# A transformer layer whose row maxima are taken ten slots ahead of their use instead of twelve

## The chip, the cores and the metric

The kernel runs on one core of one Trainium2 chip. What is measured is the time of one execution on the device, in microseconds (us). Every run of a changed kernel is set against runs of the kernel before on the same chip.

## What is computed

One layer over 8 batches of 512 tokens with 256 features, all in float32: attention with 32 query heads and 8 key and value heads of 8 features each, then a gated feed-forward part of 1024 hidden features of which, in each group of four, only the two largest by magnitude are kept. Both parts add their input and normalise.

```
q, k, v = x @ Wq.T, x @ Wk.T, x @ Wv.T        # split into heads; q and k rotated (rope)
attn    = softmax(q k^T * HEAD_DIM**-0.5) v
x = layernorm(x + attn @ Wo.T)
h = silu(x @ w_gate) * (x @ w_up)             # then 2 of 4 kept, by magnitude
x = layernorm(x + keep_2_of_4(h) @ w_down)
```

## The kernel before

The work of a batch is cut into 32 slots of two halves, and one step of the program runs 32 slots. In a step, several batches are in hand at once, each at another stage: the next but one is projected ("Z"), the next one is finished in its projection, rotated and sent to the stacks ("A"), its first maxima are taken ("M"), the present one has its scores and values computed ("B"), and the one before is in its feed-forward part ("F"). There are nine steps: an opening step in which batch 0 is prepared, and eight steps with a batch at stage B. I count the latter from 0, so "step 3" is the one from about 437 to 564 us; "middle steps" are steps 1 to 6, which have a batch before them and one after. The order of the work is written out by hand: tables say in which slot and half something happens, and each engine walks through its own program of all slots in order, waiting on counters (semaphores) that the others raise. No engine skips an instruction that waits.

*Scores.* They are computed twice. `max_scores` computes them with queries in rows (lines 586), VectorE takes the maximum over each row (`row_maximum`, line 1017, 128 tiles a batch, four a slot), and the maxima go back into the query stack `q_stack`, so that `key_scores` (line 600), which computes the scores with keys in rows, has each row's maximum taken off already. ScalarE makes the exponentials of those (line 863, two a slot), and `values` (line 616) multiplies them with v. In each half of a slot TensorE does a `burst` of two key tiles and two maxima tiles in turn, then what else the tables put there, then the values.

*The way of the maxima.* The tiles of a batch come in four quarters, `mt0` to `mt3`, of 8 slots each, wanted by the key scores at the beginning of slots 0, 8, 16 and 24. For each quarter: GpSimd splits the 32 maxima of each row in two parts (`split_maxima`, lines 1298 and 1300), TensorE transposes them into the bank `mb` (line 680, the entries `mt` of the table `MB_USES`), ScalarE copies them to `max_T` (line 890), and the sync queue moves them into the stack (`move_maxima`, line 520, two transfers). The maxima of slot s are those that key scores want `LEAD` slots later; with 12, the last 12 slots of a step and the first 20 of the next hold one batch's. A first tile of a batch waits until all reductions of the batch before are done: a pair waits for count `n - 1`, the first for all.

*The bank mb* serves one user at a time, in the order of `MB_USES`: projections (`qkv`), transposes of the rotated queries and keys (`pT`), of outputs (`ott`, `oT`), of normalised features (`xT`) and of maxima (`mt`).

*The feed-forward part* is done by half batches ("units"), each over some 26 slots of its own window. Its hidden features are compared on VectorE, the wins counted on GpSimd (`count_wins`), bounds kept on VectorE (line 1078), the products made on GpSimd (line 1330), and the deviations' inverse on GpSimd too (`inverse_std`, lines 1314 to 1323).

*GpSimd's order in a slot* is: rotation (slots 6, 7, 8), feature splits (slots 10, 12, 14), rest of the input (slot 16), split of maxima, and then the units' work. For slots 4 to 6 of a middle step before the change this gives: split 1, wins (slot 4), inverse deviation (slot 5), first rotation, products (slot 6).

*The opening step* has no keys to score. Until slot 20 it runs the projection, rotation and stacks of batch 0; at the slot where the maxima begin, TensorE first does a filler of 56 matmuls that nobody reads, then each half has a burst of two maxima tiles and five filler matmuls. In this step the projections of the next batch, `qkv0` and `qkv1`, are put three slots later than elsewhere, in slots 21 and 22; they wait for the low part of the input that GpSimd makes (`rest_of_x`, line 409).

Of the kernel before, what the change touches and what calls it, by code (L numbers as in the profile page):

```python
# [35 lines left out]
B, S, D = 8, 512, 256  # L36
# [13 lines left out]
CHUNKS = 3  # L50
SCALE = HD ** -0.5
EPS = 1e-5
LEAD = 12

HALF = S // 2

# [16 lines left out]


MB_USES = [
# [5 lines left out]
]  # L81


# [66 lines left out]
def mb_count(step, name):  # L150

    n = 0
    for stage in "ZAMBF":
        per = sum(1 for _, _, s in MB_USES if s == stage)
        b = step.plus(LAG[stage])
        n = n + (b.count(per, 0) if step.r is not None else per * min(max(b.first, 0), B))
    here = 0
    for _, use, stage in MB_USES:
        if step.plus(LAG[stage]).real:
            here += 1  # L160
        if use == name:
            return n + here
    raise KeyError(name)
# [51 lines left out]
def steps():  # L215

    for it in range(-1, B):
        yield Batch(it)
# [9 lines left out]
def layer_kernel(nc, x, xT, wqkv, wo, wg, wu, wd, ident, cos, sin, out):  # L228
    nc.disable_value_cache = True
    with ExitStack() as ctx:  # L230
# [67 lines left out]
        def gu_in(r):  # L298

            return prob[:, 4 * r:4 * r + 4, :].rearrange("p n t -> p (n t)").rearrange("p (k f m) -> p k f m", k=KC, f=8)  # L300
# [194 lines left out]
        @block.sync  # L495
        def _(sp):
            sp.dma_start(wqkv_raw[:], wqkv).then_inc(wqkv_in, 16)
            sp.dma_start(xT_sb[:], xT[0]).then_inc(xT_in, 16)
            for dst, src in ((id_f, ident), (cos_sb, cos), (sin_sb, sin)):
                sp.dma_start(dst[:], src).then_inc(early_in, 16)  # L500
            for dst, src in ((wo_sb[:], wo), (gu_in(0), wg), (gu_in(1), wu), (wd_sb[:], wd)):
                sp.dma_start(dst, src).then_inc(weights_in, 16)

            def move_x(unit, store):

                sl = slice(2 * unit.half, 2 * unit.half + 2)
                dram = (out if store else x)[unit.batch.index].rearrange("(t p) d -> p t d", p=P)[:, sl, :]
                if store:
                    sp.wait_ge(ln_done[1], unit.count(2, 2))
                    sp.dma_start(dram, xr[:, sl, :]).then_inc(out_done, 16)  # L510
                else:
                    sp.wait_ge(out_done, unit.count(16, -16))
                    sp.dma_start(xr[:, sl, :], dram).then_inc(x_in, 16)

            def move_maxima(step, b, q):

                sp.wait_ge(mb_read, mb_count(step, f"mt{q}"))
                hf, hh = q // 2, q % 2
                for i in range(PARTS):
                    sp.dma_start(q_stack[b.parity][SCORE_ROWS + i:P:ROWS, 4 * hh:4 * hh + 4, HALF * hf:HALF * hf + HALF].bitcast(F32),  # L520
                                 max_T[16 * i:16 * i + 16, q % 2, :]).then_inc(aug_in[q % 2], 16)

            for step in steps():
                bA, bM, bB, bF = (step.plus(LAG[s]) for s in "AMBF")
                if bF.real:
                    move_x(Unit(bF, 1), False)
                if bB.real:
                    move_maxima(step, bB, 1)
                if bA.plus(1).real:
                    sp.wait_ge(mb_filled, mb_count(step, "qkv3"))  # L530
                    sp.dma_start(xT_sb[:], xT[bA.plus(1).index]).then_inc(xT_in, 16)
                if bA.real:
                    sp.wait_ge(stack_set, 2)
                    sp.wait_ge(pv_done, bA.plus(-2).count(32, 32))
                    if bA.first == 0:

                        send_k(sp, bA, 0)
                        send_q(sp, bA, 0, 1)
                        send_k(sp, bA, 1)
                    else:  # L540
                        for pair in range(2):
                            send_q(sp, bA, 0, pair)
                        for pair in range(2):
                            send_k(sp, bA, pair)
                if bB.real:
                    move_maxima(step, bB, 2)
                if bF.real:
                    move_x(Unit(bF, 0), True)
                if bB.real:
                    move_x(Unit(bB, 0), False)  # L550
                if bA.real:
                    for pair in range(2):
                        send_q(sp, bA, 1, pair)
                if bB.real:
                    move_maxima(step, bB, 3)
                if bM.real:
                    move_maxima(step, bM, 0)
                if bF.real:
                    move_x(Unit(bF, 1), True)
            move_x(LAST, False)  # L560
            move_x(FIRST, True)
            sp.wait_ge(end_ln, 1)
            sp.dma_start(out[B - 1, HALF:HALF + P, :], xr[:, 2, :]).then_inc(out_done, 16)
            sp.wait_ge(out_done, 32 * B + 16)
# [3 lines left out]
        def _(pe):  # L568
# [153 lines left out]
            def burst(step, slot, half):  # L722
# [3 lines left out]
                for i in (2 * half, 2 * half + 1):  # L726
                    if bB.real:
                        key_scores(step, slot, i)
                    if slot < SLOTS - LEAD and bB.real:
                        max_scores(bB, 4 * (slot + LEAD) + i)  # L730
                    if slot >= SLOTS - LEAD and bM.real:
                        max_scores(bM, 4 * (slot + LEAD - SLOTS) + i)

            for step in steps():
# [6 lines left out]
                for slot in range(SLOTS):  # L741
                    if first and slot == SLOTS - LEAD:
                        fill(FILL_WAIT)
                    for half in range(2):
                        burst(step, slot, half)
                        if first and slot >= SLOTS - LEAD:
                            fill(FILL_MAX)
# [519 lines left out]
        def _(pool):  # L1267
# [64 lines left out]
            for step in steps():  # L1332
                bA, bM, bB = (step.plus(LAG[s]) for s in "AMB")
# [23 lines left out]
                for slot in range(SLOTS):  # L1357
                    if bA.real and not first:
                        if slot == ROPE_AT[0]:
                            pool.wait_ge(mb_read, mb_count(step, "qkv3"))  # L1360
                        if slot in ROPE_AT:
                            k = ROPE_AT.index(slot)
                            rotate(pool, nc.gpsimd, ROPE_ORDER[k], rot_step, bA.plus(-1).count(9, 3 * k))
                        if slot == ROPE_AT[-1]:
                            build_v(step, bA)
                        if slot in SPLIT_AT:
                            split(pool, nc.gpsimd, bA, SPLIT_AT.index(slot))
                    if slot == X_REST_AT and step.plus(LAG["Z"]).real and not first:
                        pool.wait_ge(x_high, step.plus(LAG["Z"]).index)
                        rest_of_x()  # L1370
                    if slot == 4 and bB.real:
                        split_maxima(bB, 1, mb_count(step.plus(-1), "mt0"))
                    if slot in (12, 20) and bB.real:
                        split_maxima(bB, slot // 8 + 1, mb_count(step, f"mt{slot // 8}"))
                    if slot == 28 and bM.real:
                        split_maxima(bM, 0, mb_count(step, "mt3") if bB.real else None)
                    for unit, at in units(step, slot):
                        if at in WINS_AT:
                            count_wins(pool, nc.gpsimd, unit, WINS_AT.index(at))
                        if at in SPARSE_AT:  # L1380
                            sparsify(unit, SPARSE_AT.index(at))
                        for norm in range(2):
                            if at == STD_AT[norm]:
                                inverse_std(unit, norm)
                        if at == REST_AT:
                            feature_rest(step, unit)
                        if at == STD_AT[1]:
                            for k in range(2):
                                normalise(pool, nc.gpsimd, unit, 1, k)
# [91 lines left out]
```

## Time and profile before

| | |
|---|---|
| median of 3 runs | 1116.9 us (1113.01 to 1117.34) |
| the profiled execution | 1115.31 us, of which its span is 1113.5 us |
| mean granted TensorE clock in it | 0.986 of full speed |
| busy: TensorE, VectorE, ScalarE, GpSimd | 94%, 82%, 64%, 45% of the span |
| chain of work that ended last | TensorE 61%, ScalarE 18%, VectorE 9%, issue 5%, GpSimd 5% |

In the profile PE is TensorE's matmuls, PEld its weight loads, DVE is VectorE, ACT ScalarE, POOL GpSimd, and SPq the queue from which most transfers are issued. "L680" is line 680 of the kernel. The busy share of TensorE is made with modelled ends of matmuls, so a busy TensorE is not one at its peak; the chain follows each piece of work back to what released it.

### The profile page before, as it was taken

How to read it: one execution, taken by the hardware profiler on the slowest of the kernel's cores; microseconds unless marked ns; L12 is line 12 of the kernel's file. 1: busy time of each engine (PE TensorE's matmuls, PEld its weight loads, DVE VectorE, ACT ScalarE, POOL GpSimd, SP SyncE). 2: the span in 40 equal slices, each digit the busy share in tenths (PEclk: the TensorE clock that was granted, in tenths of full speed). 3: DMA queues.
4: the chain of work that ended last, by engine and by line, in shares of the span. 5: the costliest groups of instructions: out<-in, count | busy, mean ns of one | idle time of the engine just before them, and what ended most of it. 6: DMA issues, size and time to landing. Idle time of an engine off the chain costs nothing.

```text
span 1113.5 us, 19728 instructions
## 1 busy us (share of the span) xinstructions
PE 1043.6 (94%) x7210; PEld 577.3 (52%) x7210; DVE 911.4 (82%) x1831; ACT 709.4 (64%) x1029; POOL 497.1 (45%) x733
## 2 busy tenths in 40 slices
PE   7998999999999999999999999999999989898996
PEld 6643445454555545454555545454554545354575
DVE  3877789798898979889898979889897989988266
ACT  2046677675667767676677767676676757666641
POOL 5413101936157542856246551765237351614325
PEclk8989999999999999999999999999999999899998
DMA  6402300041001300032001400032000500000000
GB/s 201 49 2 41 63 3 11 21 78 16 21 21 24 69 2 22 21 55 40 12 10 36 77 2 21 21 47 47 1 22 8 78 10 21 2 12 12 1 20 19
DMA packets 22384, 34.53 MB, mean 31 GB/s; under 512 B 3600, under 2 KB 12944, under 8 KB 21904
## 3 DMA queue, kind: packets, MB, share of 16 engines
q1 hardware_dynamic: 21904, 32.75, 14.9%
q8 instruction: 57, 0.93, 0.4%
q10 hardware_dynamic: 384, 0.52, 0.2%
q14 instruction: 39, 0.32, 0.1%
HBM read 12.29 MB, written 4.19 MB: 15 GB/s over the span
## 4 chain that ended last, share of the span: by engine, by line
PE 61%; ACT 18%; DVE 9%; issue 5%; POOL 5%; DMA 1%; SPq 1%; ACTq 0%; POOLq 0%; DVEq 0%
PE ps_s L600 18%; ACT prob L863 15%; PE ps_o L616 8%; PE ma L717 8%; PE ma L705 6%; PE ma L706 4%; PE ma L707 4%; DVE row_max L1017 4%; PE ps_m L586 2%; PE ma L691 2%; PE mb L629 2%; PE ma L572 2%; PE mb L674 1%; POOL hid L1330 1%; PE mb L659 1%
## 5 line engine op out<-in xcount | busy, mean ns | idle before, releaser
L1017 DVE TENSOR_REDUCE row_max<-ps_m 128x1 f32<-128x512 f32 x1024 | 661.8, 683 | 126.4 <-PE ps_m L586 124.6
L863 ACT ACTIVATE prob<-ps_s 128x1024 f32<-128x1024 f32 x512 | 525.0, 1025 | 292.7 <-PE ps_s L600 281.8
L600 PE MATMUL ps_s<-q_stack,k_stack 26*128 26x512 f32 x1024 | 272.2, 497 | 40.5 <-ACT prob L863 31.5
L616 PE MATMUL ps_o<-prob,v_aug 128*32 128x512 f32 x2048 | 275.2, 610 | 0.0
L600 PEld LDWEIGHTS ps_s<-q_stack,k_stack 26*128 26x128 f32 x1024 | 107.0, 182 | 324.2 <-ACT prob L863 256.8
L586 PE MATMUL ps_m<-k_stack,q_stack 24*128 24x512 f32 x1024 | 258.6, 497 | 7.7 <-DVE row_max L1017 6.5
L705 PE MATMUL ma<-feat_rest,wgu_sb 128*128 128x256 f32 x472 | 144.6, 306 | 0.1
L706 PE MATMUL ma<-feat_high,wgu_sb 128*128 128x256 f32 x472 | 132.5, 281 | 0.0
L707 PE MATMUL ma<-feat_high,wgu_sb 128*128 128x256 f32 x472 | 132.1, 280 | 0.0
L717 PE MATMUL ma<-wd_sb,hid 128*128 128x256 f32 x448 | 115.4, 395 | 0.0
L586 PEld LDWEIGHTS ps_m<-k_stack,q_stack 24*128 24x128 f32 x1024 | 97.6, 182 | 16.6 <-issue 9.3
L705 PEld LDWEIGHTS ma<-feat_rest,wgu_sb 128*128 128x128 f32 x472 | 88.7, 188 | 29.5 <-DVE hid L1056 16.5
L1330 POOL TENSOR_TENSOR hid<-wins,hid 128x256 f32<-128x256 bf16 x112 | 85.7, 795 | 36.2 <-DVE wins L1078 36.2
L463 POOL TENSOR_TENSOR wins<-beats 128x256 bf16<-128x256 bf16 x28 | 18.8, 671 | 181.5 <-DVE beats L1071 181.5
L717 PEld LDWEIGHTS ma<-wd_sb,hid 128*128 128x128 f32 x448 | 79.3, 189 | 25.1 <-issue 15.7
L707 PEld LDWEIGHTS ma<-feat_high,wgu_sb 128*128 128x128 f32 x472 | 88.9, 188 | 0.0
L706 PEld LDWEIGHTS ma<-feat_high,wgu_sb 128*128 128x128 f32 x472 | 88.9, 188 | 0.0
L1298 POOL CAST max_part<-row_max 128x32 fp32r<-128x32 f32 x32 | 6.7, 209 | 141.2 <-issue 103.5
L616 PEld LDWEIGHTS ps_o<-prob,v_aug 128*32 128x32 f32 x2048 | 40.4, 108 | 56.0 <-issue 55.3
L926 ACT ACTIVATE gate<-ma 128x256 f32<-128x256 f32 x118 | 45.4, 385 | 25.1 <-PE ma L707 25.1
L1053 DVE SCALAR_TENSOR_TENSOR gate<-gate,ma 128x256 f32<-128x256 f32 x118 | 48.5, 411 | 12.7 <-ACT gate L926 12.7
L572 PE MATMUL ma<-filler 128*128 128x256 f32 x338 | 56.1, 309 | 1.3 <-DVE filler L1003 1.3
(175 smaller groups left out, 1214.0 us busy)
## 6 DMA issues: line engine op xcount, KB each, us to landing
q_stack<-feat_hi SPq DMA_DIRECT2D x124, 64.0 KB
xT_sb<-in_xT SPq DMA_DIRECT2D x8, 512.0 KB, 3.7
xr<-in_x SPq DMA_DIRECT2D x16, 256.0 KB, 3.0
q_stack<-feat_lo SPq DMA_DIRECT2D x62, 64.0 KB
out<-xr SPq DMA_DIRECT2D x15, 256.0 KB, 2.2
k_stack<-feat_hi SPq DMA_DIRECT2D x64, 32.0 KB
prob<-in_wg SPq DMA_DIRECT2D x1, 1024.0 KB, 5.8
prob<-in_wu SPq DMA_DIRECT2D x1, 1024.0 KB, 7.9
```

The costliest lines, as they stand in the source:

```text
L572: nc.tensor.matmul(ma[:, 0:HALF], filler[:, 0:P], filler[:, P:P + HALF], start=True, stop=True)
L586: nc.tensor.matmul(ps_m[:, n % M_BANKS, :], q_stack[b.parity][rows, place, qt * P:(qt + 1) * P], k_stack[b.parity][rows, place // 4, :], s ...
L600: mm = nc.tensor.matmul(ps_s[:, n % 2, :], k_stack[b.parity][rows, g // GROUPS, kt * P:(kt + 1) * P], q_stack[b.parity][rows, place:place ...
L616: mm = nc.tensor.matmul(ps_o[32 * at:32 * at + 32, :], v_aug[b.parity][:, kt, g, :], prob[:, (4 * quad + i) % 8, :], start=(quad % 8 == 0) ...
L705: nc.tensor.matmul(out_, w_high, feat_rest[:, kc, :], start=(kc == 0), stop=False)
L706: nc.tensor.matmul(out_, w_rest, feat_high[:, kc, :], start=False, stop=False)
L707: mm = nc.tensor.matmul(out_, w_high, feat_high[:, kc, :], start=False, stop=(kc == KC - 1))
L717: mm = nc.tensor.matmul(ma[:, t * D:(t + 1) * D], hid[:, n, t * P:(t + 1) * P], wd_sb[:, n, :], start=(k == 0), stop=(k == 15))
L863: nc.scalar.activation(prob[:, at:at + 2, :], ps_s[:, :, :], ACT.Exp, scale=SCALE).then_inc(exp_done, 1)
L1017: nc.vector.tensor_reduce(row_max[:, q % 2, qt % 2, g, place % 4:place % 4 + 1], ps_m[:, n % M_BANKS, :], AX.X, ALU.max).then_inc(maxed, 1)
L1053: nc.vector.scalar_tensor_tensor(out=g, in0=g, scalar=1.0, in1=ma[:, 0:HALF], op0=ALU.add, op1=ALU.mult).then_inc(gate_made, 1)
L1330: nc.gpsimd.tensor_tensor(h, wins[:, t, j, :], h, ALU.mult).then_inc(sparse_made, 1)
```

## The change

The maxima are taken ten slots ahead of the key scores instead of twelve. Splits and transposes of the maxima come two slots later, each after the quarter's last tile as before: the splits in slots 6, 14, 22 and 30 instead of 4, 12, 20 and 28, the transposes in the second halves of the same slots. On the sync queue the load of the next input is put ahead of the move of maxima 1. Since `LEAD` also says where the maxima of the opening begin, its long filler and its reductions begin two slots later there.

```
-LEAD = 12
+LEAD = 10
...
-    ((2, 0), "qkv2", "A"), ((2, 1), "ott3", "F"), ((3, 0), "qkv3", "A"), ((3, 1), "oT1", "F"), ((4, 1), "mt1", "B"),
+    ((2, 0), "qkv2", "A"), ((2, 1), "ott3", "F"), ((3, 0), "qkv3", "A"), ((3, 1), "oT1", "F"), ((6, 1), "mt1", "B"),
     ((8, 1), "xT1", "F"), ((9, 1), "pT0", "A"), ((10, 1), "ott0", "B"), ((11, 1), "pT1", "A"),
-    ((12, 1), "mt2", "B"), ((13, 1), "pT2", "A"), ((18, 0), "qkv0", "Z"), ((18, 1), "ott1", "B"),
-    ((19, 0), "qkv1", "Z"), ((19, 1), "oT0", "B"), ((20, 1), "mt3", "B"), ((24, 1), "xT0", "B"),
-    ((26, 1), "ott2", "B"), ((28, 1), "mt0", "M"),
+    ((13, 1), "pT2", "A"), ((14, 1), "mt2", "B"), ((18, 0), "qkv0", "Z"), ((18, 1), "ott1", "B"),
+    ((19, 0), "qkv1", "Z"), ((19, 1), "oT0", "B"), ((22, 1), "mt3", "B"), ((24, 1), "xT0", "B"),
+    ((26, 1), "ott2", "B"), ((30, 1), "mt0", "M"),
...
-                if bB.real:
-                    move_maxima(step, bB, 1)
                 if bA.plus(1).real:
                     sp.wait_ge(mb_filled, mb_count(step, "qkv3"))
                     sp.dma_start(xT_sb[:], xT[bA.plus(1).index]).then_inc(xT_in, 16)
+                if bB.real:
+                    move_maxima(step, bB, 1)
...
-                    if slot == 4 and bB.real:
+                    if slot == 6 and bB.real:
                         split_maxima(bB, 1, mb_count(step.plus(-1), "mt0"))
-                    if slot in (12, 20) and bB.real:
+                    if slot in (14, 22) and bB.real:
                         split_maxima(bB, slot // 8 + 1, mb_count(step, f"mt{slot // 8}"))
-                    if slot == 28 and bM.real:
+                    if slot == 30 and bM.real:
                         split_maxima(bM, 0, mb_count(step, "mt3") if bB.real else None)
```

## Rows read from the trace of the kernel before

**Rows 1.** The page: busy time by engine; costliest group (busy us, mean ns | idle).

```profile
PE 1043.6 (94%) x7210; PEld 577.3 (52%) x7210; DVE 911.4 (82%) x1831; ACT 709.4 (64%) x1029; POOL 497.1 (45%) x733
...
L1017 DVE TENSOR_REDUCE row_max<-ps_m 128x1 f32<-128x512 f32 x1024 | 661.8, 683 | 126.4 <-PE ps_m L586 124.6
```

**Rows 2.** Order of time, TensorE, slots 6 and 7 of step 3 (start, length in us).

```profile
462.26 0.50 PE L586 MATMUL ps_m<-k_stack,q_stack 24*128 24x512 f32 x1
...
463.90 0.49 PE L600 MATMUL ps_s<-q_stack,k_stack 26*128 26x512 f32 x1
```

**Rows 3.** Order of time, GpSimd, slots 3 to 7 of step 3.

```profile
450.51 3.55 POOL L1330 TENSOR_TENSOR hid<-wins,hid 128x256 f32<-128x256 bf16 x4 [2.64 <-DVE wins L1078]
454.01 0.21 POOL L1298 CAST max_part<-row_max 128x32 fp32r<-128x32 f32 x1
454.30 0.25 POOL L1300 TENSOR_TENSOR max_part<-row_max,max_part 128x32 fp32r<-128x32 f32 x1
...
461.23 0.23 POOL L1314 TENSOR_SCALAR var_eps<-mv 128x2 f32<-128x2 f32 x1 [1.53 <-DVE mv L1047]
...
462.78 0.62 POOL L430 TENSOR_TENSOR rot_s<-qk,sin_sb 128x256 f32<-128x256 f32 x1
...
465.19 1.27 POOL L435 TENSOR_TENSOR qk<-qk,rot_s 128x512 f32<-128x512 f32 x1
466.43 2.57 POOL L1330 TENSOR_TENSOR hid<-wins,hid 128x256 f32<-128x256 bf16 x4
```

**Rows 4.** Order of time, slots 12 and 13 of step 3: split 2, its transposes.

```profile
487.00 0.25 POOL L1300 TENSOR_TENSOR max_part<-row_max,max_part 128x32 fp32r<-128x32 f32 x1
487.35 0.38 PE L680 MATMUL mb<-id_f,max_part 128*32 128x128 f32 x2 [0.30 <-issue]
...
488.65 0.50 PE L600 MATMUL ps_s<-q_stack,k_stack 26*128 26x512 f32 x1
```

**Rows 5.** Windows, step 1: us, TensorE busy (matmuls), granted clock, DMA share, GB/s.

```profile
261.00:262.00 1.00, 0.44 (x4) 1.00 0.00 0
...
263.00:264.00 1.00, 1.00 (x3) 0.50 0.00 0
```

**Rows 6.** The chain in order of time: projections of slot 20, steps 1 and 2.

```profile
262.06 3.47 PE ma L691 x8
...
390.74 1.92 PE ma L691 x8
```

**Rows 7.** Order of time, VectorE and TensorE, slots 19 to 22 of step 3.

```profile
514.54 1.28 DVE L1017 TENSOR_REDUCE row_max<-ps_m 128x1 f32<-128x512 f32 x2
...
516.41 0.68 DVE L1017 TENSOR_REDUCE row_max<-ps_m 128x1 f32<-128x512 f32 x1
517.24 0.47 PE L586 MATMUL ps_m<-k_stack,q_stack 24*128 24x512 f32 x1 [1.07 <-DVE row_max L1017]
...
524.71 0.50 PE L586 MATMUL ps_m<-k_stack,q_stack 24*128 24x512 f32 x1
525.56 3.14 DVE L1017 TENSOR_REDUCE row_max<-ps_m 128x1 f32<-128x512 f32 x5
```

**Rows 8.** Opening: maxima's transfers issued; GB/s in 40 slices of 54 to 60 us.

```profile
55.33 1.17 SPq L520 DMA_DIRECT2D q_stack<-max_T  x2
...
GB/s 0 0 0 0 0 0 0 0 0 0 0 0 0 0 0 0 7 89 14 0 7 89 14 0 0 0 0 0 0 0 0 0 0 0 0 0 0 0 0 0
```

**Rows 9.** Order of time, opening: filler, low part, first scores, projection, first key scores.

```profile
20.91 8.02 PE L572 MATMUL ma<-filler 128*128 128x256 f32 x56
25.41 2.40 POOL L409 TENSOR_TENSOR xT_part<-xT_sb,xT_part 128x1024 fp32r<-128x1024 f32 x1 [1.64 <-ACT xT_part L911]
29.42 0.50 PE L586 MATMUL ps_m<-k_stack,q_stack 24*128 24x512 f32 x2 [0.49 <-DMA k_stack<-feat_hi]
33.18 1.21 PE L659 MATMUL mb<-wqkv_part,xT_part 128*128 128x384 f32 x6
...
62.45 0.49 PE L600 MATMUL ps_s<-q_stack,k_stack 26*128 26x512 f32 x1
```

## The prediction

> **What bounds the kernel now.** I read the page's busy shares first, then the chain of waits, then the order of time around each place that the diff moves. TensorE is busy for almost the whole span, and VectorE's row reductions are the largest single group of work, 0.646 us of busy time each [rows 1]. So the question in every slot is which wait TensorE meets as it walks its program in order; whatever TensorE waits for in the middle of a step is added to the step, because its own work fills the slots on either side.
>
> The place to look at is slot 6 of a middle step (the third after the opening; the same order of rows stands in all six steps that have a batch before and after them). TensorE issues the second score pair of slot 6 at 462.26 and the first of slot 7 at 463.90 [rows 2]. At that time GpSimd is late: it counts wins, then waits for VectorE's statistics, starts the inverse deviation at 461.23, the first rotation at 462.78, and ends that rotation at 465.19 + 1.27 = 466.46 [rows 3]. Nobody waits for it there, since that rotation is wanted only in slot 9. The split of maxima 1 was done long before, at 454.01 to 454.55, in 0.54 us [rows 3].
>
> **The change, part by part.**
>
> *Split 1 moves from slot 4 to slot 6.* In GpSimd's program a slot's rotation stands ahead of its split, and slot 5's inverse deviation ahead of both. So split 1 now stands behind the rotation of slot 6: it can begin at 466.43, where the products of slot 6 begin today [rows 3], and ends 0.54 later, 466.97. TensorE's transposes of maxima 1 now stand in the second half of slot 6, behind the burst that begins at 462.26, and ahead of the values of that half and of all later scores. What such a wait costs can be read at slot 12 of the same step, where the split is a little late already: the split ends at 487.00 + 0.25 = 487.25, the transposes start 0.10 later at 487.35, and the next slot's scores 1.30 after that, at 488.65 [rows 4]. Put on slot 6: transposes at 467.07, scores of slot 7 at 468.37 instead of 463.90, so 4.47 us later. Behind the waiting transposes stand the values, the scores, and through these ScalarE's exponentials and VectorE's reductions; all stop. Six steps have both the rotation and the inverse deviation: 6 x 4.47 = 26.8 us. No step gets out of it: the inverse deviation waits for the statistics of slot 5, so GpSimd is late anew in each. In the first step there is no unit before it and no inverse deviation, so the rotation is done ahead; I put that at 0. In the last step there is no rotation: split 1 follows the inverse deviation, which by [rows 3] ends where the rotation starts, 462.78, so 463.32, 463.42 and 464.72, 0.8 us.
>
> Could the rotation be faster once VectorE stands still? Four products take 3.55 us in one place and 2.57 in another [rows 3]; shrunk in that ratio the rotation's 3.68 us would be 2.66 and the wait 1.0 shorter, 6 us less in all. I take it unshrunk, since nothing in these rows ties the rotation itself to VectorE, and keep the 6 us for the low end. The Trainium skill (SBUF — State Buffer, "Who interferes with whom") says that VectorE and GpSimd exclude each other on a shared pair of ports, and that a tensor_reduce never takes that pair. By that rule the sum is the unshrunk one; by the scaled rows it would be 6 us lower.
>
> *The clock after the wait.* Today, in the first middle step, TensorE works 0.44 of a microsecond at 261, after a similar pause before, and the granted clock then falls to 0.50, that is 1.2 GHz for 2.4 [rows 5]. The eight projections beside it take 3.47 us, against 1.92 in the step after [rows 6]: 1.55 us lost. A wait of over 4 us is a longer pause than that one, so I expect the fall in every one of the six: 6 x 1.5 = 9 us. Ends: 0, if ScalarE sets the pace just then, and twice that, 18, if the low level lasts twice as long.
>
> *The batch border moves from slot 20 to 22.* The first score tile of a batch waits for every reduction of the last batch, one tile more than other pairs do. Today that is at 517.24, behind the reduction of 516.41, while the tile before it was read at 514.54 + 1.28 = 515.82 [rows 7]: 1.3 us gained at slot 20. At slot 22 the same strict wait now falls behind the keep and statistics of slot 21: the reduction that begins at 525.56 ends by about 526.2, and TensorE issues today at 524.71 [rows 7]. Ends: 1.3 gained and nothing lost, or 526.35 - 524.71 = 1.64 lost and nothing gained. Moving both, VectorE catches up part of the gain: I take +0.5 per step, 3 us for six (-8 to +10). Split 3, behind the wins of slot 20 and the inverse deviation of slot 21, follows that same reduction and I see no further wait.
>
> *Splits 2 and 0, and the landing.* Split 2 now stands behind the last feature split instead of the one before, so the wait of 0.3 us in [rows 4] moves along: 0. Split 0 has only a normalisation ahead of it: 0. Each maxima transfer has 1.5 slots instead of 3.5. Its two issues begin at 55.33 and the last packets are at the slice that ends 57.45 [rows 8], so 2.1 us. For slot 8, late by 4.47 like everything, the transposes at 467.07 give a landing near 470.5, well ahead of its scores. On the sync queue the next input now goes ahead of maxima 1, which waits far longer than before; the input would otherwise have been held behind it. In this order it costs nothing. The store of a finished unit goes behind maxima 0, two slots later, and its load back is wanted four slots on: 0.
>
> *The opening.* Reductions begin two slots later in the first pass, so 8 of them go out of it, 4 halves of 2 x 0.646 = 1.29 us: -5.2. But the long filler of 56 matmuls and the first scores start "at slot 20", now slot 22, and the next input's projection is at slot 21. It was behind the filler, at 33.18, and is now ahead of it. It needs the input's low part, which GpSimd makes from 25.41 to 27.81, while the filler ran from 20.91 during that very wait [rows 9]. So: projection at 27.9, 1.2 to 2.4 us (full or half clock), filler 8.0 as now (it too began at half clock): first scores near 37.7 instead of 29.42. Today 33.03 us lie from there to the first scores by key at 62.45 [rows 9]; without 4 halves and one projection (1.0 of the row's 1.21 shows) 26.9 are left: 64.6, plus about 0.1 for the landing, which now has two halves (2.6) after the transposes. The opening is 2.2 us longer, not shorter (from -0.5, with a filler at full clock throughout, to +6 with one at half clock).
>
> *The end.* In the last step the 8 reductions come back in slots 20 and 21. TensorE's values, project and down products cover them there as in every other step; 0.5 (0 to 5.2 if nothing does).
>
> **Sum.** 26.8 + 9 + 3 + 2.2 + 0.8 + 0.5 = 42.3 us on the profiled execution's 1115.3 us (1113.5 span and 1.8 around it): 1157.6. The median of the runs is 1.6 above that execution, 0.1%, which I leave in the range. I give 1157.
>
> **The rivals.**
> *The other side: the split is on time.* If GpSimd reached split 1 by 462.7, TensorE would not wait, and 8 reductions less in the opening would be left: 1115.3 - 5.2 + 0.5 = 1110.6. It turns on 4.3 us of GpSimd in slots 5 and 6. For it speaks only that wins start 0.5 earlier without split 1 ahead; against it, that the inverse deviation hangs on the statistics and the rotation's 3.68 us stand in between [rows 3]. 4 in 100.
> *The wait is hidden,* TensorE being no bound in the slots after it: 1115 to 1120. Against: the busy share [rows 1]. 3 in 100.
> *Half is caught up* in the rest of each step, as VectorE is no longer behind: 13 + 4 + 2 = 1135. Against: bursts follow VectorE in few places. 6 in 100.
> *The clock stays low,* as each wait is followed by two falls and a step runs slots at 1.2 GHz: 1157.6 + 18 = 1176. For: the longer pause. Against: the fall in [rows 5, 6] cost one group only. 7 in 100.
> The Trainium skill (TensorE: Matmul & The Clock Gate, "Terms") puts the loss at the throttled time times the share of clock withheld. By that rule the two ends of my clock term would be set by how long the low level lasts, and the slow rival is that case.
>
> **How the numbers follow.** The forecast has 80 in 100. Low end: rotation shrunk (-6), no clock loss (-9), border free (-3): 1139.6. High end: clock 18 (+9), border at +10 (+7): 1173. So 1139 to 1173, which leaves the rivals out, 20 in 100. About 0.5% (5.6 us) tells a change from none here. Slower: forecast, half, and slow clock, 0.93; same 0.03; faster 0.04.
>
> **What would show it.** TensorE's longest waits would be those of the maxima transposes on GpSimd's split, six of over 4 us and one under 1; GpSimd's split 1 right behind a rotation; a half-clock stretch after each; slot 20 shorter and slot 22 longer; the first scores near 37 us, the first by key near 64 to 65. The forecast is wrong if the transposes in slot 6 follow their burst at once, or if the slots after them are shorter than now.

## The result, and the profile after

The changed kernel takes 1221.4 us (median of 4 runs, 1217.8 to 1226.45) against 1115.0 of the kernel before: 1.0953 times as long, 95% interval 1.0902 to 1.1004. I had forecast 1157, with 1173 as the upper end. The direction was right, the size was not: of 106 us lost I had found 42.

The page of the changed kernel: busy time by engine, the granted clock in 40 slices, the chain by line, and the costliest group.

```profile
PE 1119.7 (92%) x7190; PEld 607.7 (50%) x7190; DVE 918.5 (75%) x1831; ACT 710.0 (58%) x1029; POOL 496.0 (41%) x733
...
PEclk7989999899999999899998999899998959998999
...
PE ps_s L600 21%; ACT prob L863 13%; PE ps_o L616 11%; PE ma L717 9%; PE ma L705 6%; PE ma L706 5%; PE ma L707 5%; PE ps_m L586 4%; PE ma L691 3%; PE ma L572 2%; PE mb L659 2%; PE mb L629 2%; DVE row_max L1017 2%; PE mb L674 1%; PE mb L680 1%
...
L1017 DVE TENSOR_REDUCE row_max<-ps_m 128x1 f32<-128x512 f32 x1024 | 669.0, 683 | 232.5 <-PE ps_m L586 228.4
```

VectorE does the work of [rows 1] in almost the same time, but now stands idle 232.5 us ahead of its reductions instead of 126.4, nearly all of it waiting for TensorE's scores. The loss is on TensorE, and the reader has to ask in which slots.

The wait that was forecast is there. Slots 5 to 7 of step 3, GpSimd and TensorE in order of time (start, length):

```profile
500.10 0.50 PE L586 MATMUL ps_m<-k_stack,q_stack 24*128 24x512 f32 x1
500.61 0.62 POOL L430 TENSOR_TENSOR rot_s<-qk,sin_sb 128x256 f32<-128x256 f32 x1
...
503.02 1.26 POOL L435 TENSOR_TENSOR qk<-qk,rot_s 128x512 f32<-128x512 f32 x1
...
504.52 0.25 POOL L1300 TENSOR_TENSOR max_part<-row_max,max_part 128x32 fp32r<-128x32 f32 x1
...
504.87 0.58 PE L680 MATMUL mb<-id_f,max_part 128*32 128x128 f32 x2 [4.28 <-issue]
505.39 1.94 PE L616 MATMUL ps_o<-prob,v_aug 128*32 128x512 f32 x8
...
507.25 0.79 PE L600 MATMUL ps_s<-q_stack,k_stack 26*128 26x512 f32 x1
```

Split 1 follows the rotation, and TensorE's transposes wait 4.28 us for it. The profile calls the releaser "issue"; that it is the split is read from the two rows ahead. From the first maxima tile of the second half of slot 6 to the first scores of slot 7 there are 7.15 us, against 1.64 in [rows 2]. The values after the wait take 1.94 us instead of the 1.06 they take at full clock, since the granted clock has fallen. Windows of the same stretch (us, TensorE busy, granted clock, DMA share, GB/s):

```profile
498.00:501.00 3.00, 2.51 (x14) 1.00 0.00 0
501.00:505.00 4.00, 0.13 (x1) 0.73 0.00 0
505.00:509.00 4.00, 4.00 (x17) 0.50 0.02 8
509.00:511.00 2.00, 2.00 (x13) 0.83 0.00 0
```

What was not forecast is in half of the slots. A burst, two key tiles and two maxima tiles in turn, at slot 0 of step 3 of the changed kernel, with the values that follow it:

```profile
475.50 0.50 PE L600 MATMUL ps_s<-q_stack,k_stack 26*128 26x512 f32 x2
475.84 0.40 PE L586 MATMUL ps_m<-k_stack,q_stack 24*128 24x512 f32 x2
476.17 1.07 PE L616 MATMUL ps_o<-prob,v_aug 128*32 128x512 f32 x8
```

The same burst in the kernel before:

```profile
438.71 0.49 PE L600 MATMUL ps_s<-q_stack,k_stack 26*128 26x512 f32 x1
438.71 0.50 PE L586 MATMUL ps_m<-k_stack,q_stack 24*128 24x512 f32 x1
438.71 0.50 PE L600 MATMUL ps_s<-q_stack,k_stack 26*128 26x512 f32 x1
438.72 0.50 PE L586 MATMUL ps_m<-k_stack,q_stack 24*128 24x512 f32 x1
439.15 1.06 PE L616 MATMUL ps_o<-prob,v_aug 128*32 128x512 f32 x8
```

In the changed kernel the two key tiles start together and the two maxima tiles 0.34 us after them, and the values begin 0.67 us after the burst's start. Before, all four tiles start within 0.01 us and the values 0.44 us after them. The page's shares and waits don't name this: TensorE is simply busy for longer, 1119.7 us instead of 1043.6. It is the experiments' main subject.

The opening, in order of time: the projection now waits for the input's low part, the filler stands behind it, then come the first scores and the first scores by key. It answers to [rows 9].

```profile
28.33 2.26 PE L659 MATMUL mb<-wqkv_part,xT_part 128*128 128x384 f32 x6 [6.60 <-POOL xT_part L409]
30.39 7.49 PE L572 MATMUL ma<-filler 128*128 128x256 f32 x56
37.81 0.50 PE L586 MATMUL ps_m<-k_stack,q_stack 24*128 24x512 f32 x2
...
65.18 0.50 PE L600 MATMUL ps_s<-q_stack,k_stack 26*128 26x512 f32 x2 [0.46 <-DMA q_stack<-max_T]
```

And the border of two batches, now at slot 22: the first maxima tile waits for the last reduction, which begins behind keep and statistics. It answers to [rows 7].

```profile
571.32 0.49 PE L600 MATMUL ps_s<-q_stack,k_stack 26*128 26x512 f32 x1 [0.15 <-ACT prob L863]
...
571.91 0.18 DVE L1047 BATCH_NORM_AGGREGATE mv<-stats 128x2 f32<-128x6 f32 x1
572.01 0.66 DVE L1017 TENSOR_REDUCE row_max<-ps_m 128x1 f32<-128x512 f32 x1
...
572.82 0.47 PE L586 MATMUL ps_m<-k_stack,q_stack 24*128 24x512 f32 x1 [1.01 <-DVE row_max L1017]
```

### The profile page after: what moved, and what is told of

It is laid out like the page before. It is cut to its first block, busy times and chain, and to the rows that moved or that the text cites. A ratio compares the mean times of both kernels' runs of the same rounds, so it can differ in the third digit from the quotient of the medians.

```text
span 1223.1 us, 19688 instructions
## 1 busy us (share of the span) xinstructions
PE 1119.7 (92%) x7190; PEld 607.7 (50%) x7190; DVE 918.5 (75%) x1831; ACT 710.0 (58%) x1029; POOL 496.0 (41%) x733
## 4 chain that ended last, share of the span: by engine, by line
PE 73%; ACT 15%; issue 6%; DVE 4%; POOL 1%; DMA 0%; ACTq 0%; SPq 0%; POOLq 0%; DVEq 0%
PE ps_s L600 21%; ACT prob L863 13%; PE ps_o L616 11%; PE ma L717 9%; PE ma L705 6%; PE ma L706 5%; PE ma L707 5%; PE ps_m L586 4%; PE ma L691 3%; PE ma L572 2%; PE mb L659 2%; PE mb L629 2%; DVE row_max L1017 2%; PE mb L674 1%; PE mb L680 1%
## 5 line engine op out<-in xcount | busy, mean ns | idle before, releaser
L1017 DVE TENSOR_REDUCE row_max<-ps_m 128x1 f32<-128x512 f32 x1024 | 669.0, 683 | 232.5 <-PE ps_m L586 228.4
L616 PE MATMUL ps_o<-prob,v_aug 128*32 128x512 f32 x2048 | 286.2, 632 | 0.0
L586 PE MATMUL ps_m<-k_stack,q_stack 24*128 24x512 f32 x1024 | 240.9, 456 | 5.8 <-DVE row_max L1017 5.5
L707 PE MATMUL ma<-feat_high,wgu_sb 128*128 128x256 f32 x472 | 132.2, 280 | 0.0
L717 PE MATMUL ma<-wd_sb,hid 128*128 128x256 f32 x448 | 124.5, 419 | 0.0
L586 PEld LDWEIGHTS ps_m<-k_stack,q_stack 24*128 24x128 f32 x1024 | 102.4, 188 | 12.1 <-issue 8.5
L717 PEld LDWEIGHTS ma<-wd_sb,hid 128*128 128x128 f32 x448 | 85.0, 203 | 33.5 <-issue 23.7
L1314 POOL TENSOR_SCALAR var_eps<-mv 128x2 f32<-128x2 f32 x30 | 6.9, 229 | 174.4 <-DVE mv L1047 168.5
L1307 POOL TENSOR_TENSOR feat_rest<-feat_raw,feat_high 128x512 fp32r<-128x512 f32 x15 | 19.0, 1269 | 108.5 <-ACT feat_high L899 108.5
```

Source lines behind the costliest of these rows:

```text
L586: nc.tensor.matmul(ps_m[:, n % M_BANKS, :], q_stack[b.parity][rows, place, qt * P:(qt + 1) * P], k_stack[b.parity][rows, place // 4, :], s ...
L616: mm = nc.tensor.matmul(ps_o[32 * at:32 * at + 32, :], v_aug[b.parity][:, kt, g, :], prob[:, (4 * quad + i) % 8, :], start=(quad % 8 == 0) ...
L707: mm = nc.tensor.matmul(out_, w_high, feat_high[:, kc, :], start=False, stop=(kc == KC - 1))
L717: mm = nc.tensor.matmul(ma[:, t * D:(t + 1) * D], hid[:, n, t * P:(t + 1) * P], wd_sb[:, n, :], start=(k == 0), stop=(k == 15))
L1017: nc.vector.tensor_reduce(row_max[:, q % 2, qt % 2, g, place % 4:place % 4 + 1], ps_m[:, n % M_BANKS, :], AX.X, ALU.max).then_inc(maxed, 1)
```

## The experiments

The theory to test, formed from the bursts above: `key_scores` and `max_scores` read and load 24 or 26 partitions in one of four groups of 32 (`rows`). With a lead of twelve, a maxima tile is always in another group than the key tiles of its burst, so that all four run side by side. Which pair of the four groups a tile's burst uses goes by `(slot // 4) % 2` for key tiles and by `((slot + LEAD) // 4) % 2` for maxima tiles; with ten the two agree in slots 0, 1, 4, 5, 8, 9 and so on. There two tiles of a burst share each group that it uses, and run one after the other. The rival: the wait, its clock, the border and the opening, all forecast, are only larger than I made them.

"Middle step" below is the mean length of steps 2 to 5, from the first key scores of step 2 to those of step 6, in the profiled execution. The kernel before was run again with each set of experiments, so its median is a range.

| kernel | median, us | ratio to before (95%) | middle step, us | first key scores at, us |
|---|---|---|---|---|
| before | 1115.0 to 1117.6 | | 127.0 | 62.5 |
| changed | 1221.4 | 1.0953 (1.0902 to 1.1004) | 140.9 | 65.2 |
| e1 changed, groups apart | 1166.0 | 1.0442 (1.0423 to 1.0461) | 134.0 | 65.4 |
| e2 before, half shared | 1190.2 | 1.0668 (1.0638 to 1.0699) | 132.2 | 82.7 |
| e3 changed, split first | 1178.2 | 1.0548 (1.0513 to 1.0583) | 134.0 | 65.0 |
| e4 changed, filled wait | 1212.2 | 1.0854 (1.0814 to 1.0895) | 139.6 | 65.1 |
| e5 e1, filler at slot 20 | 1171.4 | 1.0472 (1.0422 to 1.0522) | 134.0 | 72.2 |
| e6 e5, split first | 1141.5 | 1.0227 (1.0190 to 1.0265) | 129.4 | 72.7 |
| e7 e6, banks in turn | 1128.7 | 1.0109 (1.0085 to 1.0133) | 127.2 | 71.2 |
| e8 before, banks in turn | 1107.0 | 0.9915 (0.9891 to 0.9939) | 125.9 | 62.5 |
| e9 as e2, opening as before | 1166.2 | 1.0432 (1.0396 to 1.0468) | 132.1 | 62.5 |
| e10 before, all shared, opening as before | 1255.6 | 1.1256 (1.1207 to 1.1305) | 139.2 | 62.2 |
| e11 e7, opening mended | 1113.2 | 0.9978 (0.9962 to 0.9993) | 127.3 | 58.7 |

**e1, groups apart.** The order of the 32 tiles in a quarter is moved by eight in the changed kernel, so that the groups differ in every slot again.

```
-    q, m = n // 32, n % 32
+    q, m = n // 32, (n + 8) % 32
...
-                if n in (0, 16, 32, 48):
-                    pe.wait_ge(stack_in[n // 32][n // 16 % 2], b.count(STACK_IN[n // 32], STACK_IN[n // 32]))
+                if n in (0, 8, 32, 40):
+                    pe.wait_ge(stack_in[n // 32][n // 8 % 2], b.count(STACK_IN[n // 32], STACK_IN[n // 32]))
```

> The changed kernel, with the maxima tiles of each quarter in another order, so that in every slot they lie in other row groups of the stacks than the key tiles beside them; all else as changed. Theory (shared row groups): with ten slots of lead the maxima tiles of slots 0, 1, 4, 5, 8, 9 and so on use the same 32 rows of TensorE as the key tiles beside them, and a burst of four takes 0.67 us there instead of 0.44; 0.23 x 2 halves x 16 slots x 8 steps is 59 us at most, some 45 of it visible in the slots' lengths, so about 1170 to 1180 and no burst over 0.5 us. Rival (the wait at slot 6 and the clock explain all): the order of tiles changes nothing, 1218 to 1226.

1166.0, so 55.4 us back, a little over half of the loss, though no engine does less work, and of the waits only those for the stacks stand at other tiles. The same burst, slot 0 of step 3 of this kernel:

```profile
456.45 0.50 PE L600 MATMUL ps_s<-q_stack,k_stack 26*128 26x512 f32 x1
456.45 0.49 PE L586 MATMUL ps_m<-k_stack,q_stack 24*128 24x512 f32 x1
456.45 0.50 PE L600 MATMUL ps_s<-q_stack,k_stack 26*128 26x512 f32 x1
456.46 0.50 PE L586 MATMUL ps_m<-k_stack,q_stack 24*128 24x512 f32 x1
456.89 1.07 PE L616 MATMUL ps_o<-prob,v_aug 128*32 128x512 f32 x8
```

All four start within 0.01 us, and the values 0.44 us after them. The time is below the 1170 to 1180 expected: the gain is larger than the 45 I had read from the slots, and near the ceiling of 59. It also lies where the theory puts it. From the first key scores of a slot to those of the next, mean of steps 2 to 5, each of the 16 slots whose groups agreed is 0.34 to 0.48 us shorter than in the changed kernel, about twice the 0.23 of a burst; of the other 16, slots 6 and 22 are 0.27 longer and slot 7 0.14 shorter, the rest the same within 0.1.

**e2, half shared.** The same edit in the kernel before, where it doesn't part the groups but makes the groups agree in slots 2, 3, 6, 7 and so on.

> The kernel before, lead of twelve, with the order of the maxima tiles in a quarter moved by eight, so that half of the slots (2, 3, 6, 7 and so on) share row groups between maxima and key tiles; no split, transpose or queue is moved. Theory (shared row groups): 40 to 59 us longer, about 1155 to 1175, with bursts of 0.67 us in just these slots. Rival (it is the later splits that lengthen every slot): as before, 1113 to 1118.

1190.2, 74 us more: an order that gains 55 us with ten costs time with twelve, so the rival is out, but the size is missed. The middle step is 5.2 us longer, yet the first key scores come 20 us late: the new order wants the second pair of groups eight tiles into the opening, before its transfer has landed; TensorE waits, the clock falls, and the rest of the opening runs at half clock (shown under e5, where the same happens). So this run mixes two things, and e9 repeats it without the second.

**e9, half shared, opening untouched.** As e2, with the first quarter of the first batch in its old order.

```
...
+    if b.first > 0 or q > 0:
+        m = (m + 8) % 32
...
```

> The kernel before with the order of e2 (half of the slots share row groups), but the first quarter of the first batch in its old order, so that the opening waits for no transfer sooner. Theory: e2's 74 us were 20 of an opening at half clock and about 54 of shared row groups; so 40 to 55 us over the kernel before, 1157 to 1172, first scores by key near 62.5 as before. Rival (the shared groups cost what e2 cost): 1185 or more.

1166.2, 50 us over the kernel before, with the first key scores at 62.5 as before: the theory's range. No split, transpose, transfer or queue has moved in this kernel; as in e2, waits for the stacks stand at other tiles.

**e10, all shared.** As e9, moved by sixteen: the groups agree in every slot.

> The kernel before with the maxima tiles in an order (moved by sixteen) in which every slot shares row groups between maxima and key tiles; the first quarter of the first batch in its old order. Theory (a burst is 0.23 us longer wherever groups are shared): twice e9's difference, 80 to 110 us over the kernel before, 1196 to 1226. Rival (the price in e9 comes from where the shared slots lie): as e9, or anything far from twice.

1255.6, 139 us more and beyond my range, but the middle steps fit: 12.2 us longer, where e9's half of the slots cost 5.1 and the other half (changed kernel less e1) 6.9, together 12.0. Most of the rest is the clock in step 0, which takes 168.6 us instead of 118.4 and most of which TensorE does at half clock. What goes ahead of the fall is a pause of 1.1 us at 65 us, and the kernel before has the same pause there; its clock also falls, but is back in the window from 74 to 78 us (0.93). Windows of e10, columns as above:

```profile
60.00:64.00 4.00, 3.99 (x24) 1.00 0.00 0
68.00:72.00 4.00, 4.00 (x16) 0.50 0.02 4
...
170.00:174.00 4.00, 4.00 (x14) 0.50 0.02 4
184.00:188.00 4.00, 3.71 (x28) 1.00 0.02 8
```

**e3, split first.** In the changed kernel GpSimd issues split 1 at slot 5 ahead of the inverse deviation, and so ahead of the rotation.

```
                 for slot in range(SLOTS):
+                    if slot == 5 and bB.real:
+                        split_maxima(bB, 1, mb_count(step.plus(-1), "mt0"))
...
-                    if slot == 6 and bB.real:
-                        split_maxima(bB, 1, mb_count(step.plus(-1), "mt0"))
```

> The changed kernel, with GpSimd's split of maxima 1 ahead of the inverse deviation of slot 5 and the rotation of slot 6; all else as changed. Theory (wait behind the rotation and the half clock after it): six waits of 4.3 us go, and with them the half clock of slots 6 to 8, 2 to 3 us each: 38 to 44 us shorter, about 1178 to 1184, and TensorE's wait before these transposes is under 1 us. Rival (the wait is only where other lateness shows, and it turns up at a later place): under 10 us shorter.

1178.2, 43.2 us back, as the theory has it. Split and transposes in step 3 of this kernel:

```profile
486.50 0.25 POOL L1300 TENSOR_TENSOR max_part<-row_max,max_part 128x32 fp32r<-128x32 f32 x1
...
487.14 0.39 PE L680 MATMUL mb<-id_f,max_part 128*32 128x128 f32 x2
```

The transposes follow the burst without a wait. Per middle step it is 6.9 us: 4.28 of wait, and some 2.6 left for the half clock after it.

**e4, filled wait.** In the changed kernel 30 matmuls that nobody reads stand ahead of the transposes of maxima 1 in steps 1 to 6.

```
                     q = int(name[2:])
+                    if q == 1 and 0 < b.first < B - 1:
+                        for _ in range(30):
+                            nc.tensor.matmul(mb[:, 0:HALF], filler[:, 0:P], filler[:, P:P + HALF], start=True, stop=True)
                     pe.wait_ge(max_split, b.count(4, q + 1))
```

> The changed kernel, with 30 filler matmuls (3.2 us at full clock, read by nobody) put ahead of the transposes of maxima 1 in steps 1 to 6, in the bank that these write next; the wait stays. Theory (the wait costs twice: its length, and the half clock that follows): the granted clock stays at 1 in slots 6 to 8 and 2 to 2.5 us a step come back, 12 to 15 us, about 1205 to 1210. Rival (the half clock costs nothing that other waits don't cover): 1218 to 1226.

1212.2, 9.2 us back, under the 12 to 15. At its place the theory holds; the window from the end of the wait on, with the slot after it, is at full clock:

```profile
502.00:506.00 4.00, 3.98 (x28) 1.00 0.02 8
```

But the clock now falls at the border in slot 22 in each of these steps (0.50 from 568.4 to 571.8 us in its step 3), where in the changed kernel it did so in one of steps 2 to 5. So part of what was given back is lost a few slots later: with one pause of a step taken away, the next one brings the fall.

**e5, filler at slot 20.** e1 with the opening's long filler where it was.

```
-                    if first and slot == SLOTS - LEAD:
+                    if first and slot == 20:
                         fill(FILL_WAIT)
```

> The kernel of e1 (changed, tiles of the maxima reordered so that no row groups are shared), with the opening's long filler back at slot 20, ahead of the next input's projection; all else as e1. Theory (the opening lost what it should have won because the filler went behind the projection): first scores near 30 us instead of 38, first scores by key near 58 instead of 65.4, the run 7 to 8 us under e1's 1166, about 1158. Rival (the opening is bound by something else, such as the stacks' transfers or the weights): 1166.

1171.4 instead of 1158: missed, and not by the rival either. The first scores come at 29.98, as expected, but the fifth half waits for the stack, and from there on a half lasts 2.09 us instead of 1.28 until the first key scores, at half clock:

```profile
35.25 0.86 PE L572 MATMUL ma<-filler 128*128 128x256 f32 x5
38.34 0.80 PE L586 MATMUL ps_m<-k_stack,q_stack 24*128 24x512 f32 x2 [2.24 <-DMA k_stack<-feat_hi]
39.06 1.44 PE L572 MATMUL ma<-filler 128*128 128x256 f32 x5
40.43 0.79 PE L586 MATMUL ps_m<-k_stack,q_stack 24*128 24x512 f32 x2
```

That wait was made by e1's order of tiles, and e1 itself escaped it only because its scores began at 38.

**e6 and e7, repaired, then with banks in turn.** e6 is e5 with e3's edit. e7 also lets the three banks of the maxima's scores go on in turn across the border, so that the first tile of a batch waits no more strictly than others:

```
-                    pe.wait_ge(maxed, b.count(TILES, n - 1 if n else 0))
+                    pe.wait_ge(maxed, b.count(TILES, n - 1))
...
-                nc.tensor.matmul(ps_m[:, n % M_BANKS, :], ...
+                nc.tensor.matmul(ps_m[:, (TILES * b.first + n) % M_BANKS, :], ...
...
```

VectorE's reduction reads the banks in the same order.

> The kernel of e5 with split 1 ahead of the inverse deviation and the rotation, as in e3: the lead of ten is kept, the three costs found are undone. Theory (shared row groups, wait with its half clock, opening are the whole of the loss): about 1158 less 38 to 43, 1113 to 1120, within 0.5% of the kernel before. Rival (a lead of ten costs something more by itself): 1125 or more. If the shorter opening counts in full: 1108 to 1112.

> The kernel of e6 with the three banks of the maxima's scores taken in turn across the border of two batches, so that the first tile of a batch needs no stricter wait than the others. Theory (the strict wait at slot 22 costs 1.5 us and often a half clock after it): 6 steps of 1.5 to 3 us, 9 to 18 us under e6, about 1100. Rival (VectorE is late there anyway and the wait only shifts): as e6 within 3 us.

e6 is 1141.5, not 1113 to 1120: it carries e5's opening (first key scores at 72.7) and the border. The split ahead gives back 29.9 us here (e5 to e6), not the 43.2 of e3: 4.6 a middle step, little more than the wait of 4.28 alone, since the clock now falls at the border in each of them, as in e4 (0.50 from 542.0 to 545.4 us in step 3 of e6). e7 takes 12.8 us off, in the theory's range for the difference; the 1100 named with it started from an e6 that was not reached.

**e8, before with banks in turn.** The same edit alone in the kernel before.

> The kernel before, lead of twelve, with the same taking in turn of the three banks across the border, which lies at slot 20 there. Theory: slot 19 to 20 loses its 1.3 us in each of six steps, 6 to 9 us, about 1108. Rival (VectorE is late there anyway): 1114 to 1118.

1107.0, ratio 0.9915 (0.9891 to 0.9939): faster than both kernels, by 0.85% of the one before: some 9 us, at the upper end of the 6 to 9 expected. Slot 20 of its step 3, where [rows 7] had 517.24 with a wait of 1.07, is this:

```profile
511.76 0.50 PE L600 MATMUL ps_s<-q_stack,k_stack 26*128 26x512 f32 x1
512.06 0.47 PE L586 MATMUL ps_m<-k_stack,q_stack 24*128 24x512 f32 x1
```

Key tile and maxima tile are 0.30 us apart instead of 1.57.

**e11, the opening mended.** e7 with the first quarter of the first batch in its old order.

> The kernel of e7 (lead of ten, row groups apart, split 1 ahead, filler at slot 20, banks in turn), with the first quarter of the first batch in its old order, so that the opening waits for no transfer. Theory (e5 to e7 lost 13 us to a wait for the stack and half clock in the opening): first scores by key near 58 instead of 71, the run 12 to 14 us under e7's 1128.7, about 1115. Rival: 1128. Whether a lead of ten beats one of twelve is read against e8's 1107.

1113.2, 15 us under e7 (12 to 14 expected), with the first key scores at 58.7: what was left of the loss in e7 was the opening's. With groups apart, split 1 ahead, filler in place and banks in turn, a lead of ten is about even with the kernel before (0.9978, 0.9962 to 0.9993). It doesn't reach e8, the kernel with twelve and the same banks: its opening is 3.8 us shorter, its middle steps 1.3 us longer. The traces show where these 1.3 us stand (mean of steps 2 to 5): slot 10 is 0.85 longer and slot 22 0.71, the others together 0.2 shorter. In slot 10 of e11's step 3 TensorE waits 0.84 us ahead of the feed-forward matmuls, which start 0.1 us after GpSimd has made `feat_rest`, what they read first; in slot 22 it waits 0.67 us ahead of the transposes of maxima 3. Neither wait was taken away in a run.

## Why the prediction was wrong

**The step that failed** is the list of parts itself. The prediction took the lead for a delay: it followed the splits, transposes, transfers and waits that come later, and never asked which key tile each maxima tile now stands beside in a burst. Moving `LEAD` by two moves every maxima tile by two slots against the key tiles, and the groups of rows change every four. So in half of the slots two tiles of a burst want the same rows, and a burst lasts 0.67 us instead of 0.44. That term had the price 0 without being named; e1 measures it at 55 us, 6.9 a middle step, and e9 and e10 show it in the kernel before, where no split and no transfer moved: 5.1 a middle step for half of the slots, 12.2 for all. The trace of the kernel before holds the hint, though none of its rows in the prediction do: the four tiles of a burst start within 0.01 us (438.71 above), and why they can is the question that was not put. The Trainium skill (TensorE: Matmul & The Clock Gate, "Part 3: Packing small matmuls — row/col tiling", "The mechanism") says that small matmuls run concurrently in tiles of the array, and that a weight load goes ahead of matmuls in flight where its row group doesn't conflict with theirs, or where it goes into the background weight buffer. The trace agrees on the tiles: 0.44 us for four tiles in four groups, 0.67 us for the same four in two. In the burst of the changed kernel it is the matmuls that wait: the weight loads of the maxima tiles begin at 475.61, 0.11 us after the key tiles in the same groups, their matmuls only at 475.84.

**The terms that were there**, against what the runs showed:

- *Split 1 behind the rotation.* Right in place and order: six waits of 4.26 to 4.28 us, one of 0.66 in the last step, none in the first. They were put at 4.47 a step with what follows, 0.8 and 0. The rotation was rightly left unshrunk: it took 3.67 us (500.61 to 504.28), though VectorE stood still from 501.91 on.
- *The clock after the wait.* Right in kind, too small: 1.5 us a step forecast, some 2.6 shown (e3's 6.9 less the wait). Together with the wait 36.6 us were forecast for the whole run, last step included, and e3 gave back 43.2. The half clock lasts for about 7 us of the windows above, some 2 of them inside the wait, longer than the 3.47 us projection I sized it by. The 2.6 holds for a kernel with shared groups: with the groups apart the fall only moves to the border (e6).
- *The border.* Forecast as 0.5 a step on balance. Both halves are seen: slot 20 is 1.0 us shorter than before (mean of steps 2 to 5), though its bursts are longer, and slot 22 is 1.75 longer, with 1.01 us of the strict wait in it; what the balance leaves out is the fall of the clock that it sets off in some steps, or in all of them once the wait at slot 6 is filled (e4). Banks in turn are worth 12.8 us in a repaired kernel with ten, 8 to 10 with twelve.
- *The opening.* Right: first scores at 37.81 (37.7 forecast), first key scores at 65.18 (64.6), so longer and not shorter. That the first is met within 0.1 us is partly luck: the projection began 0.4 us later than put, at 28.33, and the filler took 7.49 us instead of 8.0.
- *Splits 2, 3 and 0, the landing, the end.* In the middle steps the transposes of maxima 2, 3 and 0 wait under 0.5 us; the landing cost the opening 0.46 us (0.1 forecast) and no later slot over 0.25. The end was not tested by itself.

Without the missed term the sum would be compared with e1's 1166.0: inside the range, 9 us above the forecast. Of the 106 us, e1 gives back 55 and e3 43, each tried alone. The two don't simply add: with the groups apart the split ahead is worth 29.9 us, and what is missing turns up at the border, where banks in turn give 12.8. The profiled execution also has one step of 149.6 us instead of 140.9, with the granted clock at half for 27 us around slots 19 to 22 of step 6. In e1's profiled execution step 6 is 13.9 us shorter, twice what a middle step is, so some 7 of e1's gain there are this stretch and not the bursts. Two of the changed kernel's four runs are 7 us shorter, with a mean granted clock of 0.965 instead of 0.955 and 0.951, which fits a run without the stretch; what sets it off was not tried.

The rivals: the split was not on time, the wait was not hidden, half was not caught up. "The clock stays low" was nearest in number, for another reason.

## What to carry to other kernels

A lead in a hand-written schedule is a phase as well as a delay: when a stream of small matmuls is moved against another, look up for each pair that will now stand side by side which partitions they use, and read a burst's length from the order of time, since busy shares and waits don't show two tiles that queue inside TensorE. A short operation moved to a later slot takes its place behind everything that its engine has there; add up what that is before anything else. And a first tile of a batch that waits more strictly than the rest is worth the counting that removes it.

## What the runs showed of the hardware that I had not expected

- Four tiles with contractions of 24 and 26 rows and 512 columns take 0.44 us in four row groups and 0.67 us in two.
- A pause can cost far more than itself. In e5 a wait of 2.24 us in the opening is followed by half clock from 38 to 80 us, past the first key scores; a half of the opening with two score tiles and five fillers takes 1.28 us at 2.4 GHz before the wait and 2.09 us at 1.2 GHz after it. At 65 us the kernel before and e10 have the same pause (TensorE busy for 0.05 and 0.00 of that microsecond). Before, the low clock ends in the window from 74 to 78 us; in e10 it is 0.50 from 68 to 176 us, though TensorE is busy for 108.00 of these 108.00 us. The Trainium skill (TensorE: Matmul & The Clock Gate, "What's actually happening") says that activity releases the throttle; these windows show a TensorE that the profile counts as fully busy and that is not released for a hundred microseconds. Why it is held in one kernel and not in the other stays open.
